# A mixture-of-experts layer on one core: 24 shared units ahead and 40 behind instead of 32 and 32, and a token's two sums in neighbouring rows

### What does this kernel compute?

```python
x = layernorm(x + attention(x))                    # B=8, S=1024, D=256, 16 heads of 16
probs   = softmax(x @ gate_w.T)                    # 8192 tokens, 8 experts
w, i    = top_k(probs, 2); w = w / sum(w)
combine = sum(one_hot(i) * w)
eo      = silu(x @ w_gate[e]) * (x @ w_up[e]) @ w_down[e]      # inner width 352
out     = sum_e combine[t, e] * eo[e, t]
shared  = sigmoid(x @ shared_gate) * (silu(x @ sw_gate) * (x @ sw_up) @ sw_down)
x = layernorm(x + out + shared)
```

### What was edited?

The two buffers for sums become one with two rows per token: row 2t takes the start and the even units' adds, row 2t+1 the odd units'. GpSimd works out the row number ahead of each add. SEND has 24 units (and copies 40 tiles), SUM has 40. In SUM the 64 tiles are items: per unit its own tile, and in three units of five also one of the 24 tiles of SEND. One DMA loads an item's two rows per token side by side (256 KB), GpSimd adds them in SBUF (`join`), and slots, statistics and stores go item by item, with ten slots instead of six pairs. GpSimd's `inverse` of unit q comes after the joins of unit q+4, as it came after the adds before; VectorE's `mean_shift` and ScalarE's `normalise` move to the end of their turn. The normalised tile goes to the ring `u_out`.

```diff
-    HALF = TT // 2
+    HALF = 3 * TT // 8
...
-    SR = 6
+    SR = 10
...
+    def items(q):
+        first = q + 3 * (q // 5) + min(q % 5, 3)
+        return range(first, first + 1 + (q % 5 < 3))
+
+    def own_item(q):
+        return items(q)[-1]
...
+    def sums_of(t, part):
+
+        return sums_rows[bass.ds(2 * t * P, 2 * P), :].rearrange("(p s) d -> p s d", s=2)[:, part, :]
...
-            def load_sums(q):
-                if q == 0:
+            def load_sums(i):
+                if i == 0:
 
                     for k in range(U):
                         sp.wait_ge(added[k], 16 * (ROUTED // U))
-                if q >= SR:
-                    sp.wait_ge(f_norm, 2 * (q - SR) + 2)
-                for h in range(2):
-                    sp.dma_start(s_in[:, q % SR, h, :], tile_of(sums_rows, q + h * HALF)).then_inc(s_ld[q % SR], 16)
...
+                if i >= SR:
+                    sp.wait_ge(f_norm, i - SR + 1)
+                sp.dma_start(s_in[:, i % SR, :, :], sums_of(tile_of_item(i), slice(0, 2))).then_inc(s_ld[i % SR], 16)
...
             def add_rows(u):
+
+                nc.gpsimd.tensor_scalar(sum_row[:, u % U, :], token[:, u % NT_RING, :], 2.0, float(u % 2), ALU.mult, ALU.add
+                                        ).then_inc(row_done, 1)
+                pool.wait_ge(row_done, u - HALF + 1)
                 pool.wait_ge(y_ev, u + 1)
...
-            def add_odd(q):
-                pool.wait_ge(s_ld[q % SR], S_ALL * (q // SR + 1))
-                for h in range(2):
-                    nc.gpsimd.dma_start(s_in[:, q % SR, h, :], tile_of(odd_rows, q + h * HALF), accum_op=ALU.add
-                                        ).then_inc(summed[q % SR], 16)
-
-            for q in range(4):
-                add_odd(q)
-            for q in range(HALF):
-                if q + 4 < HALF:
-                    add_odd(q + 4)
-                inverse(q, q % SR)
+            def join(i):
+                pool.wait_ge(s_ld[i % SR], 16 * (i // SR + 1))
+                nc.gpsimd.tensor_tensor(s_in[:, i % SR, 0, :], s_in[:, i % SR, 0, :], s_in[:, i % SR, 1, :], ALU.add
+                                        ).then_inc(joined, 1)
...
+            for q in range(UNITS - LAST + 4):
+                if q < UNITS - LAST:
+                    for i in items(q):
+                        join(i)
+                if q >= 4:
+                    inverse(q - 4)
...
@@ scalar
-                if phase(u - 7) == SUM:
-                    normalise(u - 7 - LAST)
                 if phase(u - 2) == EXPERTS:
                     result(u - 2)
+                if phase(u - 7) == SUM:
+                    normalise(u - 7 - LAST)
@@ vector
-                if phase(u - 7) == SUM:
-                    mean_shift(u - 7 - LAST)
                 if phase(u - 2) is not None:
                     hidden_low(u - 2)
...
                 if phase(u + 7) == EXPERTS:
                     mark_tiles(u + 7)
+                if phase(u - 7) == SUM:
+                    mean_shift(u - 7 - LAST)
```

More of the change, by code:

```diff
@@ L633, in _, with feed_forward @@
             misc(next(order))
-def feed_forward(nc, x, ctx_in, outT, out_b, gatesT, w_gate, w_up, w_down, x1_rows, sums_rows, odd_rows, out, sem):
+def feed_forward(nc, x, ctx_in, outT, out_b, gatesT, w_gate, w_up, w_down, x1_rows, sums_rows, out, sem):
     T, D = x.shape
@@ L705, in token_tile, with tile_of_item @@
         return u if phase(u) == SEND else u - ROUTED
+    def items(q):
[3 more added lines that the diff above has]
+        return items(q)[-1]
+    def tile_of_item(i):
+        q = next(q for q in range(UNITS - LAST) if i in items(q))
+        return HALF + q if i == own_item(q) else 3 * (q // 5) + q % 5
     def tile_of(a, t):
         return a[bass.ds(t * P, P), 0:D]
+    def sums_of(t, part):
+        return sums_rows[bass.ds(2 * t * P, 2 * P), :].rearrange("(p s) d -> p s d", s=2)[:, part, :]
     def body(k, i, lag):
@@ L750, in feed_forward @@
         token = sb("token", [P, NT_RING, 1], mybir.dt.uint32)
+        sum_row = sb("sum_row", [P, U, 1], mybir.dt.uint32)
         w_row = sb("w_row", [P, U, 1])
[L752 to L756, removed]
+        stats2 = sb("stats2", [P, U2, 2, 6])
+        mv2 = sb("mv2", [P, U2, 2, 2])
+        veps = sb("veps", [P, U2, 2, 1])
+        rstd2 = sb("rstd2", [P, U2, 2, 1])
+        shift = sb("shift", [P, U2, 2, 1])
         def over(name, shape, dt=F32):
@@ L795, in feed_forward @@
                 tops = router("tops", [P, 5, TT, 1])
-                tile_sum = router("tile_sum", [HALF * 2, NE], BF16)
+                tile_sum = router("tile_sum", [TT, NE], BF16)
                 need = router("need", [NE, 1])
@@ L805, in feed_forward @@
             s_in = over("s_in", [P, SR, 2, D])
-            normed = over("normed", [P, 2, 2, D])
-            over("to_the_routers_end", [P, 768])
             uT = [over(f"uT_{part}", [P, 2, DK, P], F32R) for part in ("hi", "lo")]
@@ L873, in feed_forward @@
         w_done = sem("w_done")
+        row_done = sem("row_done")
         u_ld = [sem(f"u_ld{k}") for k in range(U2)]
         gathered = [sem(f"gathered{k}") for k in range(U2)]
-        summed = [sem(f"summed{k}") for k in range(SR)]
+        joined = sem("joined")
         added = [sem(f"added{k}") for k in range(U)]
@@ L891, in feed_forward @@
         s_ld = [sem(f"s_ld{k}") for k in range(SR)]
-        f_step = sem("f_step")
+        f_stat = sem("f_stat")
+        f_mean = sem("f_mean")
         f_std = sem("f_std")
@@ L896, in feed_forward @@
         passed = sem("passed")
-        o_st = [sem(f"o_st{k}") for k in range(2)]
+        o_st = [sem(f"o_st{k}") for k in range(U)]
         R_SUB = 2
@@ L907, in feed_forward @@
         TABLES = 20
-        F_STEPS = 4
-        S_ALL = 2 * 16
         block = ctx.enter_context(nc.Block())
@@ L977, in copy_tile @@
             def copy_tile(t):
-                sp.dma_start(tile_of(sums_rows, t), tile_of(x1_rows, t)).then_inc(copied, 16)
+                sp.dma_start(sums_of(t, 0), tile_of(x1_rows, t)).then_inc(copied, 16)
             def store_weights():
@@ L985, in store_shared, with store_sums @@
                 sp.wait_ge(y_ev, u + 1)
-                sp.dma_start(tile_of(sums_rows, u), u_out[:, u % U, :]).then_inc(y_st[u % U], 16)
-            def load_sums(q):
-                if q == 0:
+                sp.dma_start(sums_of(u, 0), u_out[:, u % U, :]).then_inc(y_st[u % U], 16)
+            def load_sums(i):
+                if i == 0:
                     for k in range(U):
                         sp.wait_ge(added[k], 16 * (ROUTED // U))
-                if q >= SR:
-                    sp.wait_ge(f_norm, 2 * (q - SR) + 2)
-                for h in range(2):
-                    sp.dma_start(s_in[:, q % SR, h, :], tile_of(sums_rows, q + h * HALF)).then_inc(s_ld[q % SR], 16)
-            def store_sums(q):
-                sp.wait_ge(f_norm, 2 * q + 2)
-                for h in range(2):
-                    sp.dma_start(tile_of(out, q + h * HALF), normed[:, q % 2, h, :]).then_inc(o_st[q % 2], 16)
+                if i >= SR:
+                    sp.wait_ge(f_norm, i - SR + 1)
+                sp.dma_start(s_in[:, i % SR, :, :], sums_of(tile_of_item(i), slice(0, 2))).then_inc(s_ld[i % SR], 16)
+            def store_sums(i):
+                sp.wait_ge(f_norm, i + 1)
+                sp.dma_start(tile_of(out, tile_of_item(i)), u_out[:, i % U, :]).then_inc(o_st[i % U], 16)
             for k in range(U):
@@ L1011, in _ @@
                 if phase(u) == SEND:
-                    copy_tile(HALF + u)
+                    for t in range(HALF + u * (TT - HALF) // HALF, HALF + (u + 1) * (TT - HALF) // HALF):
+                        copy_tile(t)
                 if u == 12:
@@ L1017, in _ @@
                 if phase(u - 5) == SUM:
-                    load_sums(u - 5 - LAST)
+                    for i in items(u - 5 - LAST):
+                        load_sums(i)
                 if phase(u - 10) == SUM:
-                    store_sums(u - 10 - LAST)
+                    for i in items(u - 10 - LAST):
+                        store_sums(i)
             sp.wait_ge(comb_st, 16)
             for s in o_st:
-                sp.wait_ge(s, 16 * HALF + 16)
+                sp.wait_ge(s, 16 * (TT // U) + 16)
         @block.gpsimd
@@ L1094, in add_rows @@
                 nc.gpsimd.indirect_dma_start(
-                    out=(sums_rows, odd_rows)[u % 2], out_offset=bass.IndirectOffsetOnAxis(ap=token[:, u % NT_RING, :], axis=0),
+                    out=sums_rows, out_offset=bass.IndirectOffsetOnAxis(ap=sum_row[:, u % U, :], axis=0),
                     in_=u_out[:, u % U, :], in_offset=None, compute_op=ALU.add).then_inc(added[u % U], 16)
@@ L1100, in _ @@
                 if u - 6 == HALF:
-                    pool.wait_ge(copied, 16 * HALF)
+                    pool.wait_ge(copied, 16 * (TT - HALF))
                     for k in range(U):
@@ L1108, in _, with inverse @@
                     gather(u)
```

(63 more changed lines are left out.)

### What did one profiled run look like?

The page is one execution under the profiler, slowest core; times in us unless marked ns, Lnnn a source line. Parts: engine busy times, 40 slices in busy tenths (PEclk is TensorE's granted clock), DMA queues, the critical chain, the costliest instruction groups (busy, mean ns, idle before and its releaser), DMA issues. The chain is left out here.

```text
span 2480.1 us, 59416 instructions
## 1 busy us (share of the span) xinstructions
PE 2371.9 (96%) x19578; PEld 1467.3 (59%) x19578; DVE 1928.9 (78%) x3364; ACT 1660.3 (67%) x3449; POOL 813.4 (33%) x990
## 2 busy tenths in 40 slices
PE   7999999999999999999999998799999999999875
PEld 4344344344344344444444334688999999999875
DVE  6788988988988988988988994886666666665444
ACT  3778887887878878888878885653355555555444
POOL 1321221222212212212212001540067777776444
PEclk8999999999999999999999999999999999999988
DMA  4454554544544544544444542874434444444776
GB/s 104 75 99 82 100 99 79 103 97 77 108 93 79 117 67 70 108 68 73 86 70 77 85 72 89 276 223 96 116 69 76 75 75 75 75 75 80 153 165 154
DMA packets 192832, 245.68 MB, mean 99 GB/s; under 512 B 49992, under 2 KB 161320, under 8 KB 192560
## 3 DMA queue, kind: packets, MB, share of 16 engines
q1 hardware_dynamic: 157232, 197.49, 37.9%
q0 software_dynamic: 35328, 44.62, 11.5%
HBM read 83.96 MB, written 60.43 MB: 58 GB/s over the span
## 5 line engine op out<-in xcount | busy, mean ns | idle before, releaser
L471 DVE TENSOR_REDUCE rmax<-ps_rows 128x1 f32<-128x1024 f32 x1024 | 1245.6, 1225 | 150.8 <-PE ps_rows L539 128.9
L428 ACT ACTIVATE probs<-ps_cols 128x512 f32<-128x512 f32 x2048 | 1113.5, 598 | 166.9 <-PE ps_cols L553 90.5
L539 PE MATMUL ps_rows<-k_r,q_r 64*128 64x512 f32 x2048 | 752.5, 448 | 4.8 <-DVE rmax L471 3.2
L553 PE MATMUL ps_cols<-q_r,k_r 64*128 64x512 f32 x2048 | 753.8, 447 | 1.0 <-issue 1.0
L564 PE MATMUL ps_o<-probs,v_st 128*32 128x256 f32 x8192 | 654.7, 391 | 0.0
L553 PEld LDWEIGHTS ps_cols<-q_r,k_r 64*128 64x128 f32 x2048 | 305.3, 185 | 404.2 <-ACT probs L428 300.6
L339 POOL TENSOR_TENSOR mparts<-rmax,zeros 128x8 fp32r<-128x8 f32 x128 | 26.0, 203 | 1165.9 <-DVE rmax L471 1165.9
L564 PEld LDWEIGHTS ps_o<-probs,v_st 128*32 128x32 f32 x8192 | 161.3, 108 | 380.1 <-ACT probs L428 264.5
L539 PEld LDWEIGHTS ps_rows<-k_r,q_r 64*128 64x128 f32 x2048 | 305.1, 186 | 20.6 <-DVE rmax L471 17.3
L1428 DVE TENSOR_TENSOR ff_hid<-ff_hid,ff_ps_u 128x352 f32<-128x352 f32 x200 | 104.1, 520 | 150.0 <-PE ff_ps_u L1587 150.0
L1085 POOL DMA_INDIRECT ff_u_in<-x_rows,ff_token x136 | 135.0, 993 | 159.5 <-DVE ff_token L1422 120.2
(11 more groups left out here) (244 smaller groups left out, 3635.6 us busy)
## 6 DMA issues: line engine op xcount, KB each, us to landing
q_r<-parts SPq DMA_DIRECT2D x768, 64.0 KB, 2.3
k_r<-parts SPq DMA_DIRECT2D x768, 64.0 KB, 2.4
odd_rows<-zeros SPq DMA_DIRECT2D x65, 128.0 KB, 2.1
ctx_d<-ctx_sb SPq DMA_DIRECT2D x8, 1024.0 KB, 5.0
ff_c_in<-ctx_d SPq DMA_DIRECT2D x64, 128.0 KB, 2.9
ff_x_in<-in_x SPq DMA_DIRECT2D x64, 128.0 KB, 2.8
x_rows<-ff_x SPq DMA_DIRECT2D x64, 128.0 KB, 2.5
ff_u_in<-x_rows SPq DMA_DIRECT2D x64, 128.0 KB, 2.3
```

The lines of the kernel that those rows point to most:

```text
L428: nc.scalar.activation(probs[:, g % PROBS, j * MM_N:(j + 1) * MM_N], ps_cols[i % BANKS][:, :], ACT.Exp, scale=SCALE).then_inc(exp_done, 1)
L471: nc.vector.tensor_reduce(rmax[:, n % 2, qt:qt + 1], ps_rows[i % 2][:, :], AX.X, ALU.max).then_inc(rows_free, 1)
L539: mm = pe.matmul(ps_rows[i % 2][:, j * MM_N:(j + 1) * MM_N], q_r[HIGH_ROWS:HIGH_ROWS + KP, n % RING, qt * P:(qt + 1) * P], k_r[HIGH_ROWS:H ...
L553: pe.matmul(ps_cols[i % BANKS][:, :], k_r[0:KP, n % RING, kt * P:(kt + 1) * P], q_r[0:KP, n % RING, j * MM_N:(j + 1) * MM_N], start=True, ...
```

### How long did it take before?

| | before |
|---|---|
| median of the runs | 2477.69 us |
| the profiled execution: own time, span | 2481.9 us, 2480.1 us |
| busy share: PE, DVE, ACT, POOL | 96%, 78%, 67%, 33% |
| EXPERTS, 1900 to 2200 us | 83 units, PE busy all 300 us |
| GpSimd in EXPERTS, per unit | idle 0.75 us until the scaled result is there, 0.30 us ahead of the gather |
| first and last load of sums | 2304.2 us, 2461.3 us |
| last normalised tile begins | 2476.5 us |

### What was expected?

TensorE was taken to bound EXPERTS, and the slot loop SUM. TensorE leaving EXPERTS at about 2271 us, SUM's 144 to 162 us and a 9 us tail gave a span of 2424 to 2442, so 2436 us, range 2421 to 2462.

### What happened to the run time?

New time over old: 0.9829, so faster.

The changed kernel took 2435.7 us, the median of four runs (2434.4 to 2439.0), beside 2478.4 us for the kernel before: a ratio of 0.9829, 95% interval 0.9812 to 0.9846, some 43 us. The profiled execution took 2436.2 us, its span is 2434.5 us.

The account below looks back on a forecast made before the run.

Parts of the forecast that it names:

- The main cause: In SUM, before: a late inverse in the slot loop stalls TensorE, 180 us for 32 units where 116 would do.
- the credit given to the moved units: Eight units moved from SEND, at 3.61 us each, to SUM: everything from EXPERTS on comes 29 us earlier.
- The loop: SUM's new slot loop, normalise to normalise: some 9.2 us for about 2.25 units of slots, 4.1 us per unit.
- the load: Loading a slot anew in SUM's loop: 3.8 us of the 9.2.
- the normalise: ScalarE's normalise in SUM's loop: 1.2 us of the 9.2.
- the inverse: GpSimd's inverse in SUM's loop: 1.5 us of the 9.2, from instructions of 0.59 and 0.71 us before.
- SyncE's queue: The queue ahead of the load in SUM's loop: 0.8 us of the 9.2.
- the tail: The end of the span, after SUM's TensorE work: about 9 us.
- the 180 us: SUM before: 32 units from 2299.7 us, where the last expert unit leaves TensorE, to 2480.1 us.
- SUM on TensorE: SUM's TensorE work over 40 units after the change: 144 to 162 us, the first six units free of the loop.
- SUM began: The start of SUM after the change: TensorE leaves EXPERTS at about 2271 us.
- the row number: GpSimd's row number in EXPERTS: should fit into the 0.75 us it idles before the add.
- The named way to a slower kernel: EXPERTS at 3.9 us (+39 us), SUM starved at 4.9 us a unit (+34 us): about 2505 us; slower: chance 0.04.

### Why was the prediction right, and which steps were not?

Forecast were 2436 us with a range of 2421 to 2462 us; 2435.7 us was measured (ratio 0.983).

- **The main cause, shown.** The last stage, SUM (32 units of 128 tokens before, 40 after, in which each tile's two sums are loaded, joined, normalised and stored), was not bound by TensorE but by the latency of a loop over buffer slots: a tile is normalised, its slot is loaded anew, GpSimd handles the load, and only behind that in its fixed order comes the inverse that the next normalise needs. The kernel before with nothing changed but this distance, adds issued three units ahead of the inverse instead of four, took 2442.1 us, 0.985 of before: 36 of the 43 us. The late inverse did its harm in two ways: it paced the loop, and it held up a step of VectorE that TensorE needs, so that TensorE idled and its granted clock fell. With only VectorE's shift and ScalarE's normalise moved behind the steps that feed TensorE, the kernel before took 2469.8 us beside 2481.7, and the loop stood alone on the chain with 10.1 us for two units. The change gets there by another way, a shorter loop and a TensorE that does not wait for it. TensorE's time per unit of SUM fell from 5.23 to 3.66 us; it was busy 78% of SUM at a granted clock of 0.87 before, and 98% at 1.00 after.
- **What the parts are worth.** The join is GpSimd's add in SBUF in place of the accumulating DMA; the late places are those of VectorE's shift and ScalarE's normalise at the end of their turn, behind the steps that feed TensorE. With 24 shared units ahead of the expert units and 40 behind them, the four combinations took 2471.5 us (neither part, 0.9960 of before), 2458.4 us (late places only, 0.9916), 2450.5 us (join only, 0.9884) and 2435.7 us (both, 0.9829). The join is worth 0.76 to 0.87%, 19 to 22 us; the late places 0.44 to 0.55%, 11 to 14 us. Within intervals of about 0.0016 either way they add up.
- **Wrong: the credit given to the moved units.** The forecast began with eight units taken out of SEND, the stage ahead of the expert units, 29 us. The expert units did end 26 us earlier. But with 32 and 32 units restored, and the joins three units ahead to keep four tiles in the loop, the kernel took 2434.8 us, 0.9824 of before, against 0.9829. Whatever leaves SEND comes back in SUM at the same 3.6 us once TensorE bounds both. The moved units did shorten the time only while the loop still paced SUM, by at most the 10 us of the run with neither the join nor the late places, which also has the new slots and the one buffer for sums.
- **Mis-sized: the loop.** It was put at 9.2 us and 4.1 us per unit. One measured turn took 8.3 us, 3.7 us per unit, and TensorE 3.66. Three terms were too large: the load (3.8 us forecast, 2.7 to 3.4 us in the chain), the normalise (1.2 us forecast, 0.6 in that turn) and the inverse (1.5 us forecast, 1.0 measured). SyncE's queue went the other way, 1.8 us for 0.8. GpSimd's small add has a mean of 0.59 us in the kernel before, but 0.20 us after, since its span before overlaps that of the DMA issue ahead of it. The load was no slower with twice the bytes: in SUM 256 KB landed in a median of 2.9 us, and 128 KB in 3.1 us both in the kernel before and with the accumulating DMA put back. Why is not shown, as the share of the DMA engines in use differs too (0.67, against 0.73 and 0.77); with 32 and 32 units, at 0.78 and without accumulating DMAs, 256 KB took 3.2 us.
- **Mis-sized the other way: the tail.** 9 us were forecast from the last down projection on, 14.7 us were measured. The trace of the kernel before had the figure, 13.0 us; the 180 us that the forecast read as the time of SUM's 32 units hold this tail, and TensorE's part was 167. VectorE makes the statistics of a unit only after the shift of the unit before, which waits for GpSimd's inverse, which waits for statistics. GpSimd's timeline at the end of the changed kernel shows the ladder, a step every 1.7 to 2.1 us (2.1 us in the kernel before):

```profile
2423.83 0.19 POOL L1139 TENSOR_TENSOR ff_veps<-ff_mv,ff_eps 128x2 f32<-128x2 f32 x1 [1.15 <-DVE ff_mv L1481]
2424.10 0.70 POOL L1143 TENSOR_TENSOR ff_rstd<-ff_veps,ff_minus_half 128x2 f32<-128x2 f32 x1
2425.95 0.20 POOL L1139 TENSOR_TENSOR ff_veps<-ff_mv,ff_eps 128x2 f32<-128x2 f32 x1 [1.15 <-DVE ff_mv L1481]
...
2427.75 0.19 POOL L1139 TENSOR_TENSOR ff_veps<-ff_mv,ff_eps 128x1 f32<-128x1 f32 x1 [0.83 <-DVE ff_mv L1481]
...
2429.41 0.19 POOL L1139 TENSOR_TENSOR ff_veps<-ff_mv,ff_eps 128x1 f32<-128x1 f32 x1 [0.83 <-DVE ff_mv L1481]
```

- **The errors cancelled.** SUM on TensorE at 146 us lay near the low end of the 144 to 162 forecast; the tail was 6 us longer and SUM began 3 us later than forecast. That the middle of the range was hit is in part luck, by offsetting misses. Of the 3 us, about 1.7 are, by an estimate, a granted clock of 0.89 and 0.94 between 1700 and 1720 us, where it was 1.00 before; the rest was not traced, nor why the clock fell there.
- **Right: the row number.** It took 0.24 us of GpSimd per unit and fitted into the 0.75 us in which GpSimd waited; the expert units kept their 3.61 us. The named way to a slower kernel, GpSimd slowing the expert units to 3.9 us and the loop starving TensorE at 4.9 us per unit, did not come about; its two terms, 39 and 34 us on top of 2436, give 2509 us and not 2505, and the unit of SUM in the kernel before took 5.23 us and not 4.9.

### What carries over to other kernels?

Where a ring of buffers is refilled by what the stage itself finishes, count the units between a free slot and the step that frees the next, and set the loop's latency against that many units of the bounding engine; one unit more of distance was worth 36 us here, with no byte or instruction saved. On each in-order engine put a step that waits for a long way round behind the steps that feed the bounding engine. And before work is moved from one stage to another, ask what bounds both: between two stages that TensorE bounded alike it gained nothing here (0.9824 of before with the units back in place, 0.9829 with them moved).

### What did the runs show of the hardware?

- An accumulating DMA of 128 KB issued by GpSimd holds the DMA engines longer than a plain one. In a 90 us stretch of SUM, with the accumulating DMA alone put back, such DMAs held the 16 DMA engines 32.5% of the time for 4.20 MB, plain ones 43.4% for 11.71 MB: twice as long per MB. The median plain load there landed in 3.1 us, against 2.9 us for twice the bytes without accumulating DMAs.
- GpSimd's span for such a DMA, 0.9 to 1.05 us, says nothing of its flight: it landed a median of 3.5 to 4.2 us after its issue in three kernels that have it. The Trainium skill, in "Perfetto Trace Analysis", section "Summary: the profiler window per engine type", says that the window of a software DMA ends with its descriptors; the trace agrees, with spans of 0.9 to 1.05 us for flights of 3.5 to 4.2.
- A short GpSimd instruction behind such a DMA has an overlapping span: the 128x2 add shows 0.84 us behind a pair of them in the kernel before (begins at 2353.44 us, where the DMAs' span runs from 2352.28 to 2354.06) and 0.20 us behind a compute instruction, but ends only 0.2 us after the DMAs' span. Its mean is no price for it elsewhere.
- A DMA share of 0.73 and 162 GB/s were no sign of a DMA bound: the same DMAs reached 0.99 and 230 GB/s with the adds three units ahead of the inverse instead of four.
